# A four-part network on one core: shared gated products moved into the first routing, and the attention's front end reordered

### Which function is being tuned?

```python
x = x + conv0(ln(x))      # A: top 2 of 8 experts, plus a shared network
t = t + ffn0(ln(t))       # B: top 1 of 8 experts
x = x + attention(ln(x))  # C: 12 heads of 16, relative positions
t = t + ffn1(ln(t))       # D: top 2 of 8 experts

# A, the shared network, inner width 512
shared = (gelu(xf @ w1.T + b1) * (xf @ w3.T + b3)) @ w2.T + b2
# C
attn = (q * hd**-0.5) @ k.T
attn = attn + rel_h + rel_w   # rel_h: q times a row table by the key's row, rel_w by its column
out = softmax(attn) @ v
```

### What does the change do?

In stage A the four products of block 0 are put among the last transposes of the front, with filler among the earlier ones. Block 1 goes ahead of `ranks`, blocks 2 to 4 between `ranks` and `table`, blocks 5 to 7 behind it, and the two fillers around the table go. VectorE gates five of the blocks at points inside its routing chain. The weights of the shared output layer have a semaphore of their own.

Ahead of stage C the spreading of the relative tables moves from GpSimd to ScalarE, as twelve scaled copies, and GpSimd clears the ring only after the last normalised tile. One query block runs among the transposes; one key block goes ahead of the relative products and three behind them; keys for half of the tokens are spilled first and the other half after the first ring load; the second half of the values is made between the first scores and the maxima of step 0. The copies out of the banks are divided anew between VectorE and ScalarE.

```diff
-        q_banks, k_banks = bank[2:6], bank[6:8] + bank[0:2]
-        relh_banks, relw_banks = q_banks, k_banks
+        q_banks, k_banks, v_banks = bank[2:6], (bank[6], bank[2], bank[3], bank[4]), (bank[5], bank[0], bank[6], bank[5])
+        relh_banks, relw_banks = bank[2:6], (bank[7], bank[0], bank[1], bank[6])
+        QKV_ORDER = (0, 2, 1, 3)
...
-            sp.dma_start(sw2, a["sw2"].rearrange("(k p) d -> p k d", p=P)).then_inc(shared_in, 16)
+            sp.dma_start(sw2, a["sw2"].rearrange("(k p) d -> p k d", p=P)).then_inc(shared_out_in, 16)
...
             sp.wait_ge(c_q, 4)
-            spill(q_dram[:, 0:HD], q_rel[:, 0])
-            sp.wait_ge(c_k, 4)
-            spill(k_dram, k_all)
+            spill(q_dram[:, 0:HD], q_rel[:, 0], c_spilled)
             sp.wait_ge(c_relh, 8)
-            spill(q_dram[:, HD:2 * HD], q_rel[:, 1])
+            spill(q_dram[:, HD:2 * HD], q_rel[:, 1], c_spilled)
             sp.wait_ge(c_relw, 8)
-            spill(q_dram[:, 2 * HD:3 * HD], q_rel[:, 2])
+            spill(q_dram[:, 2 * HD:3 * HD], q_rel[:, 2], c_spilled)
+            sp.wait_ge(c_k, 2)
+            spill(k_dram[:, :, :, 0:HALF], k_all[:, :, 0:HALF], c_spilled)
...
-            for s in range(RING):
+            augment(0)
+            sp.wait_ge(c_k, 4)
+            spill(k_dram[:, :, :, HALF:TOKENS], k_all[:, :, HALF:TOKENS], c_spilled_late)
+            for s in range(1, RING):
                 augment(s)
+            sp.wait_ge(c_spilled_late, 16)
...
-            pool.wait_ge(rel_in, 32)
-            for m, rows in zip(rel, rel_rows):
-                pool.tensor_tensor(m.rearrange("p a (k r) -> p (a k) r", r=PAIRS),
-                                   rows.rearrange("p (a o) -> p a o", o=1).broadcast_to([CH, SIDE * SIDE, PAIRS]),
-                                   own_pair.rearrange("p (o r) -> p o r", o=1).broadcast_to([CH, SIDE * SIDE, PAIRS]),
-                                   ALU.mult).then_inc(rel_ready, 1)
+            pool.wait_ge(Cn.xn, NT)
 
             link(pool.memset(key_place, 0.0))
...
+            act.wait_ge(attn_zeroed, 1)
+            act.wait_ge(rel_in, 32)
+            act.wait_ge(B.y_ps, B.tiles)
+            for m, rows in zip(rel, rel_rows):
+                for r in range(PAIRS):
+                    last = act.activation(m.rearrange("p a (k r) -> p (a k) r", r=PAIRS)[:, :, r], rows, ACT.Copy, scale=own_pair[:, r:r + 1])
+                last.then_inc(rel_ready, 1)
...
-            for n in range(4):
-                act.wait_ge(c_k_ps, n + 1)
-                act.activation(k_all[:, n // 2, 512 * (n % 2):512 * (n % 2) + 512], k_banks[n][0:CH, :], ACT.Copy,
+            def key_block(i):
+                n = QKV_ORDER[i]
+                act.wait_ge(c_k_ps, i + 1)
+                act.activation(k_all[:, n // 2, HALF * (n % 2):HALF * (n % 2) + HALF], k_banks[i][0:CH, :], ACT.Copy,
                                scale=HD ** -0.5).then_inc(c_k, 1)
-            for g in range(4):
+
+            key_block(0)
+            for g in range(2):
                 act.wait_ge(c_relw_ps, g + 1)
-                src = relw_banks[g][0:CH, :].rearrange("p (x h b y) -> p h x b y", x=4, h=2, b=BATCH)
-                dst = q_rel[:, 2].rearrange("p h (b y x) -> p h x b y", b=BATCH, x=SIDE)
+                src, dst = relw_block(g)
                 for h in range(2):
                     act.activation(dst[:, h, 4 * g:4 * g + 4], src[:, h], ACT.Copy).then_inc(c_relw, 1)
+            for i in range(1, 4):
+                key_block(i)
...
-                        if t % GROUP == GROUP - 1 and t < NT - 1:
+                        if alongside:
+                            alongside(t - 1)
+                        elif t % GROUP == GROUP - 1 and t < NT - 1:
                             keep_warm(between)
...
-            keep_warm(8)
-            front(A, 0)
+            keep_warm(10)
+
+            def shared_product(n, i):
+
+                f, toks = slice(n % 4 * P, n % 4 * P + P), slice(n // 4 * HALF, n // 4 * HALF + HALF)
+                made, w, o = ((shared_gate_ps, sw1, shared_gate_banks[n % 3]), (shared_up_ps, sw3, shared_up_banks[n % 3]))[i // 2]
+                if i % 2 == 0:
+                    pe.matmul(o, w[0:CH, 0, f], xnt_a[0:CH, 0, toks], start=True, stop=False)
+                else:
+                    pe.matmul(o, w[0:CH + 1, 1, f], xnt_a[0:CH + 1, 1, toks], start=False, stop=True).then_inc(made, 1)
 
             def shared_up(n):
-
-                f, toks = slice(n % 4 * P, n % 4 * P + P), slice(n // 4 * HALF, n // 4 * HALF + HALF)
                 if n >= 3:
                     pe.wait_ge(shared_hid, n - 2)
-                for made, w, o in ((shared_gate_ps, sw1, shared_gate_banks[n % 3]), (shared_up_ps, sw3, shared_up_banks[n % 3])):
-                    pe.matmul(o, w[0:CH, 0, f], xnt_a[0:CH, 0, toks], start=True, stop=False)
-                    pe.matmul(o, w[0:CH + 1, 1, f], xnt_a[0:CH + 1, 1, toks], start=False, stop=True).then_inc(made, 1)
-
-            pe.wait_ge(shared_in, 16 * 6)
-
-            shared_up(0)
+                for i in range(4):
+                    shared_product(n, i)
+
+            def beside_front(t):
+
+                if t < NT // 2 - 1:
+                    keep_warm(2)
+                elif t < NT - 1:
+                    if t == NT // 2 - 1:
+                        pe.wait_ge(shared_in, 16 * 4)
+                    shared_product(0, t - NT // 2 + 1)
+
+            front(A, 0, beside_front)
+            shared_up(1)
             ranks(A)
-            for n in range(1, 3):
+            for n in range(2, 5):
                 shared_up(n)
-            keep_warm(18, bank[7])
             table(A)
-            keep_warm(9, bank[6])
-            for n in range(3, 2 * FA // P):
+            for n in range(5, 2 * FA // P):
                 shared_up(n)
             pe.wait_ge(A.row_of, 1)
...
+            def qkv_block(first, n, o):
+                for c in range(2):
+                    rows = CH + c
+                    last = pe.matmul(o[0:CH, :], wqkv[0:rows, c, first + n // 2 * CH:first + n // 2 * CH + CH],
+                                     xnt[0:rows, c, HALF * (n % 2):HALF * (n % 2) + HALF], start=(c == 0), stop=(c == 1))
+                return last
+
+            def query_block(i):
+                qkv_block(0, QKV_ORDER[i], q_banks[i]).then_inc(c_q_ps, 1)
+
+            def key_block(i):
+                qkv_block(C, QKV_ORDER[i], k_banks[i]).then_inc(c_k_ps, 1)
+
+            def value_block(g):
+                for t in range(2 * g, 2 * g + 2):
+                    o, toks = v_banks[g][:, (t % 2) * C:(t % 2 + 1) * C], slice(t * P, (t + 1) * P)
+                    pe.matmul(o, xnt[0:CH, 0, toks], wqkv[0:CH, 0, 2 * C:3 * C], start=True, stop=False)
+                    last = pe.matmul(o, xnt[0:CH + 1, 1, toks], wqkv[0:CH + 1, 1, 2 * C:3 * C], start=False, stop=True)
+                last.then_inc(c_v_ps, 1)
+
+            def rel_block(i, g):
+                by_place = q_rel[:, 0].rearrange("p h (b y x) -> p h b y x", b=BATCH, x=SIDE)
+                for at in range(4 * g, 4 * g + 4):
+                    src = by_place[:, :, :, at, :] if i == 0 else by_place[:, :, :, :, at]
+                    last = pe.matmul((relh_banks, relw_banks)[i][g][0:CH, (at % 4) * P:(at % 4 + 1) * P], rel[i][:, at, :], src,
+                                     start=True, stop=True)
+                last.then_inc((c_relh_ps, c_relw_ps)[i], 1)
+
             for t in range(NT):
-                if t % GROUP == 0 and t > 0:
+                if t == 6:
+                    pe.wait_ge(c_xt, 4)
+                    pe.wait_ge(attn_in, 32)
+                    query_block(0)
+                elif t % GROUP == 0 and t > 0:
                     keep_warm(3)
                 pe.wait_ge(Cn.xn, t + 1)
                 if t >= 2:
                     pe.wait_ge(c_xt, t - 1)
                 transpose_rows(xn[:, t, :], x_ps[t % 2]).then_inc(c_xt_ps, 1)
-            pe.wait_ge(attn_in, 32)
-            for first, banks, made in ((0, q_banks, c_q_ps), (C, k_banks, c_k_ps)):
-                for n in range(4):
-                    toks = slice(512 * (n % 2), 512 * (n % 2) + 512)
-                    if first == 0:
-                        pe.wait_ge(c_xt, 4 * (n % 2) + 4)
-                    o = banks[n][0:CH, :]
-                    for c in range(2):
-                        rows = CH + c
-                        w = wqkv[0:rows, c, first + n // 2 * CH:first + n // 2 * CH + CH]
-                        last = pe.matmul(o, w, xnt[0:rows, c, toks], start=(c == 0), stop=(c == 1))
-                    last.then_inc(made, 1)
-
+            query_block(1)
+            pe.wait_ge(c_xt, 8)
+            query_block(2)
+            query_block(3)
+            key_block(0)
+
+            pe.wait_ge(rel_ready, 2)
             pe.wait_ge(c_q, 4)
-            pe.wait_ge(rel_ready, 2)
-            by_place = q_rel[:, 0].rearrange("p h (b y x) -> p h b y x", b=BATCH, x=SIDE)
```

(126 more changed lines are left out.)

### What did one profiled run look like?

How to read it: one execution, slowest core, us unless ns; L and a number is a source line. 1 busy time by engine, 2 the same in 40 slices (tenths; PEclk the granted TensorE clock), 3 DMA queues, 4 the chain that set the end, 5 groups by cost and what they waited for, 6 DMA issues and landing times.

```text
span 558.2 us, 18419 instructions
## 1 busy us (share of the span) xinstructions
PE 497.8 (89%) x7628; PEld 422.6 (76%) x7628; DVE 294.3 (53%) x743; ACT 161.8 (29%) x276; POOL 193.7 (35%) x308
## 2 busy tenths in 40 slices
PE   6989997999998699998499899999797799999980
PEld 6664887988897699997338766667487799999970
DVE  5442444666556755653812346655258565665544
ACT  2201232434302144340114033433310344344320
POOL 5312035676521545522750000000021554554430
PEclk9999997999999999999788879999999999999995
DMA  8981026766442011113014429991030111111105
GB/s 251 289 234 29 0 79 208 197 190 192 128 129 82 23 31 47 39 31 90 15 58 122 123 95 258 254 241 43 1 114 1 38 32 46 38 42 44 39 23 176
DMA packets 47797, 56.82 MB, mean 102 GB/s; under 512 B 5276, under 2 KB 39710, under 8 KB 47713
## 3 DMA queue, kind: packets, MB, share of 16 engines
q1 hardware_dynamic: 41492, 44.54, 29.2%
q0 software_dynamic: 4992, 10.23, 6.4%
q10 hardware_dynamic: 1232, 0.89, 0.6%
HBM read 42.66 MB, written 12.98 MB: 100 GB/s over the span
## 4 chain that ended last, share of the span: by engine, by line
PE 68%; DVE 11%; DMA 8%; SPq 5%; issue 3%; POOL 2%; DVEq 1%; ACT 0%; POOLq 0%
PE bank L788 20%; PE bank L803 13%; PE bank L949 5%; DMA gather<-x_rows,fetch_row 4%; PE bank L970 4%; PE bank L909 3%; SPq L337 2%; PE bank L985 2%; PE bank L713 2%; PE bank L920 2%; PE bank L871 2%; PE bank L764 2%; PE bank L767 2%; PE bank L849 2%; PE bank L850 2%
## 5 line engine op out<-in xcount | busy, mean ns | idle before, releaser
L788 PE MATMUL bank<-xt,arena 65*64 65x64 f32 (+1 forms) x3712 | 123.4, 222 | 4.0 <-DVE xt L1204 3.1
L788 PEld LDWEIGHTS bank<-xt,arena 128*64 128x64 f32 (+1 forms) x3712 | 121.9, 138 | 6.2 <-DVE xt L1204 3.6
L617 ACT ACTIVATE hidt<-bank 128x384 f32<-128x384 f32 (+1 forms) x104 | 46.8, 450 | 137.4 <-PE bank L788 132.0
L713 PE MATMUL bank<-ident 128*128 128x128 f32 x548 | 68.4, 282 | 6.2 <-POOL token_at L469 4.0
L803 PE MATMUL bank<-w,hidt 128*64 x384 | 72.4, 326 | 0.0
L805 PE MATMUL bank<-arena,hidt 128*64 128x192 f32 x384 | 72.4, 326 | 0.0
L1199 DVE COPY arena<-w 128x768 f32 (+1 forms) x128 | 64.3, 564 | 13.5 <-issue 8.4
L509 POOL DMA_INDIRECT y_rows<-gather,store_row x52 | 62.4, 1201 | 23.7 <-POOL store_row L507 22.3
L713 PEld LDWEIGHTS bank<-ident 128*128 128x128 f32 x548 | 65.0, 196 | 7.3 <-POOL token_at L469 4.0
L499 POOL DMA_INDIRECT gather<-x_rows,fetch_row x52 | 55.6, 1069 | 39.6 <-POOL fetch_row L496 35.7
L1226 DVE TENSOR_TENSOR gather<-bank,w_bias 64x192 f32<-64x192 f32 x64 | 22.7, 355 | 57.7 <-PE bank L805 57.1
(11 more groups left out here) (179 smaller groups left out, 816.5 us busy)
## 6 DMA issues: line engine op xcount, KB each, us to landing
w<-in_w_b SPq DMA_DIRECT2D x8, 576.0 KB
w<-in_w_d SPq DMA_DIRECT2D x8, 576.0 KB
x_rows<-xn SPq DMA_DIRECT2D x20, 192.0 KB, 2.3
arena<-in_fc SPq DMA_DIRECT2D x8, 384.0 KB
w<-in_w_b SPq DMA_DIRECT2D x8, 384.0 KB
w<-in_w_d SPq DMA_DIRECT2D x8, 384.0 KB
xn<-y_rows SPq DMA_DIRECT2D x12, 192.0 KB, 3.2
q_rows<-w SPq DMA_DIRECT2D x3, 768.0 KB, 4.3
```

What stands on the lines that cost most here:

```text
L617: act.activation(hidt[u][:, n * per:(n + 1) * per, :], h_ps[u][n][:, 0:per * P].rearrange("p (k t) -> p k t", t=P), ACT.Gelu).then_inc(s.h ...
L713: pe.matmul(scratch[:, 0:P], ident[:, :], ident[:, :], start=True, stop=True)
L788: last = pe.matmul(h_ps[u][n][g * SEG:(g + 1) * SEG, k * P + half * SEG:k * P + (half + 1) * SEG], s.tile_w[u][half][0:rows, c, f:f + SEG] ...
```

### What were the times without the change?

| | before |
|---|---|
| time, median of 3 (lowest to highest) | 558.42 us (556.75 to 558.55) |
| profiled execution: time, span | 559.85 us, 558.2 us |
| busy: TensorE, VectorE, ScalarE, GpSimd | 89%, 53%, 29%, 35% |
| the chain that ended last, by engine | TensorE 68%, VectorE 11%, DMA 8% |
| queries to DRAM (q_rows, 768 KB), issue to landing | 4.3 us |

### What happened to the run time?

Change in run time: -3.2%.

| | before | changed kernel |
|---|---|---|
| time, median (lowest to highest) | 558.48 us, 4 runs (556.75 to 562.46) | 541.66 us, 4 runs (538.85 to 542.70) |
| profiled execution: time, span | 559.85, 558.2 us | 538.85, 537.1 us |
| busy: TensorE, VectorE, ScalarE, GpSimd | 89%, 53%, 29%, 35% | 90%, 54%, 31%, 34% |

The changed kernel takes 0.9681 of the time before, 95% interval 0.9618 to 0.9745, that is 14 to 21 us less.

A forecast was written before the change was run, and what follows sets the result against it. TensorE was taken to bound both places, in the first by its program order. From 558.4 us, 5.5 us for the earlier experts and 7.5 us net for the attention's front were subtracted, giving about 545.5 us, range 540 to 552.

The forecast's parts named there:

- its largest term: Attention's front: first scores near 308 us instead of 316.36, less 1.5 us for values put later, 7.5 us net.
- GpSimd's product holds VectorE: Attention's front: GpSimd's table product holds VectorE's last two normalisations at 6.00 us for two, where two took 0.66 us.
- Its price of 5 us: Attention's front: tables on ScalarE give back 5 us, all on the path, since the transposes wait for the normalisations.
- The bound on the rest of the attention's front: Before the first scores: relative tables' spill, its landing (4.3 us) and first ring load stay on the path; scores near 308 us.
- 5, 1.7, 5.2 and 4 us: Attention's front: tables on ScalarE, one query block among the transposes, three key blocks and half the values off the path.
- The reordering of queries, keys and values: Attention's front: query block among transposes (1.7 us), three key blocks and half the values off the path (5.2 and 4 us).
- Stage A, 5.5 us: First stage: two of five shared blocks move before the table, which starts near 41.9 us; no second filler; experts 5.5 us earlier.
- The strongest way to a slower kernel, the table beyond 48 us and products at half clock: Slow block 0 and gated blocks delay the table; query, key, relative products lack filler: 561 us; chance of slower 0.03.
- The sum: Whole kernel: 558.4 - 5.5 - 7.5, about 545.5 us, with both gains carried unchanged to the end.

### Why was the prediction right in the total, with its largest term too small?

The main cause of the 17 us (558.48 to 541.66) is that the relative-position tables are no longer spread by GpSimd while VectorE normalises the last two tiles. With nothing but that moved (tables on ScalarE, clearing later), the kernel took 546.71 us, 0.9756 (0.9675 to 0.9838) of the kernel before. The whole attention part took 544.95 us, 0.9722 (0.9640 to 0.9804), and the stage A part alone 552.18 us, 0.9821 (0.9730 to 0.9912). The two parts alone add up to 25 us against 17 us for the whole change; with intervals as wide as these, the whole times say which part is large and no more.

The stretches show what each part does, from VectorE's first addition of the expert results to the first scores, and from there to the last scores (all read from the timelines, in us):

| kernel | to the first scores | first to last scores | sum |
|---|---|---|---|
| before | 53.84 | 73.10 | 126.94 |
| before, with filler in TensorE's two waits | 50.94 | 73.10 | 124.04 |
| before, with the tables moved | 44.47 | 70.18 | 114.65 |
| before, with the whole attention part | 38.51 | 71.85 | 110.36 |
| the changed kernel | 39.17 | 71.89 | 111.06 |

Point by point:

- **GpSimd's product holds VectorE: right as a mechanism.** The two normalisations took 6.00 us beside the product on GpSimd and 0.67 us without it, and TensorE began the queries 5.4 us sooner. The Trainium skill, page "SBUF — State Buffer", section "Who interferes with whom", says that VectorE in a mode with two ports, which `tensor_scalar` can enter, contends with GpSimd: the one that issues first has the shared pair of ports for its whole instruction, and the other is blocked. The trace agrees: GpSimd's first product started at 270.97 us, the normalisation at 271.04 us; the two products took 5.70 us together (to 276.67 us), and the transposes of tiles 6 and 7 started at 274.00 and 277.09 us, one behind each product.
- **Its price of 5 us: too small, and this is the first step that failed.** The tables alone took 12.3 us out of the two stretches (126.94 - 114.65). 5.4 us are VectorE's delay, which the forecast had right. The other 6.9 us are products that had run at half rate and now ran at the fast one: queries and keys took 13.8 us instead of 16.6 (2.8 us); the values 7.0 instead of 8.1 us (1.2 us); and a spell at half rate behind the first scores was gone (2.9 us). The prediction counted the wait and not what stands behind it. That filling the idle wait is enough for the first of the three is shown by a kernel with GpSimd's product left in place and filler in the two waits: VectorE was held for 6.01 us as before, queries and keys took 13.8 us, and the time fell to 0.9918 (0.9886 to 0.9951). Its values still took 8.2 us and its spell among the scores stayed. The second is a matter of where a spell at half rate falls, as the last section shows; whether the tables have anything to do with that, and with the third, is open. So 8.2 us of the 12.3 are shown to come from the tables' wait. The whole time fell by 9 to 18 us, so the other runs probably gained more than these 8.2 us too; by what is not shown.
- **The bound on the rest of the attention's front: wrong, and this is the second step that failed.** The forecast gave TensorE's order 5, 1.7, 5.2 and 4 us, 15.9 us in all, and then held the first scores at about 308 us instead of 316.36, because the relative tables' spill, its landing and the ring load stay on the path. (It wrote 7.5 us net; 8.4 less 1.5 is 6.9.) The first scores came 14.7 us sooner after the first addition (53.84 to 39.17), and 15.3 us with the attention part alone. With the relative products 11.9 us earlier by its own terms, the forecast leaves some 15 us from their end to the scores, an estimate from its numbers; with the attention part alone this took 10.5 us (289.92 to 300.41 us). The chain does limit, but level with TensorE's order: the first scores waited 0.19 us for the ring load, and its last link was the spill of the first half of the keys, not that of the relative tables.
- **The reordering of queries, keys and values: a gain of the forecast's size, by other terms.** Of the forecast 7.5 us it had 2.5 us net. Beyond the tables it took 6.0 us ahead of the scores (44.47 to 38.51) and gave back 1.7 us behind them, 4.3 us net by these traces. The three key blocks did not leave TensorE's way to the scores; they only moved behind the relative products, where they took 6.8 to 7.7 us at partly half rate instead of 5.2. What left it is half of the values (4.3 us) and 24 of the 32 filler products ahead of the scores (2.7 us), while the query block among the transposes made the last of these 1.1 us later. In the whole time the gain can't be resolved: 544.95 against 546.71 us, with intervals that overlap.
- **Stage A, 5.5 us: right within 1.3 us, by the wrong route.** The experts started 6.8 us earlier (70.64 to 63.83 us). It was forecast that block 0 among the transposes runs at the slow rate, the table comes late, at 41.9 us, and fast products stand behind it. In fact TensorE ran at its fast rate from about 10 us on; the table started at 38.1 us, nearly as before, because GpSimd waits until 36.5 us for the store of one empty row, which stands in the DMA queue behind the expert weights (read from the chain of waits; no run moved that store). So the lead was spent in an idle wait of 4.13 us, and the products behind it ran at half rate, 2.8 us. What is left is the two blocks that moved ahead of the table (6.9 us) and the second filler (2.4 us) less that 2.8 us, 6.5 us, and the table's own 0.3 us. Without the added filler the granted clock was 0.50 from 11 to 31.6 us and the forecast sequence came about, table at 42.4 us and no idle wait, and the experts started at 65.3 us. That the wrong route gave the gain within 1.3 us is luck.
- **The strongest way to a slower kernel, the table beyond 48 us and products at half clock: part of it happened, at a price too small to matter.** The table came at 38.1 us. The key products and the products behind the table did run at half rate for some us, which cost 2.5 us (7.7 instead of 5.2) and 2.8 us.
- **The sum.** 13 us were forecast and 16.8 us measured (14 to 21). The two parts shown in the stretches make 6.8 + 15.9 = 22.7 us in the profiled pair, whose spans differ by 21.1 us; this pair lies further apart than the medians. The rest is scatter of stages that the change doesn't touch: from the first expert tile to the addition of stage B's results it was 191.9 us before and 189.8 us after, from the last scores to the end 168.7 and 172.5 us, and with filler in the changed kernel's gap 192.8 and 168.7 us. So single stretches of the trace resolve a microsecond where the whole time does not. With the attention at 15.9 us where 7.5 were forecast, that the time still fell inside 540 to 552 us owes something to luck.

The half rate itself is read as the granted clock. Windows of the kernel before and, below, of the changed kernel (stretch: length, busy TensorE, its weight loads, VectorE, ScalarE, GpSimd, then granted clock, DMA share, GB/s):

```profile
271.00:277.00 6.00, 1.56 (x10) 0.94 (x8) 5.96 (x2) 1.02 (x3) 5.92 (x4) 0.67 0.00 0
277.50:283.40 5.90, 5.90 (x10) 2.06 (x9) 0.69 (x1) 0.38 (x1) 5.12 (x12) 0.52 0.01 1
283.40:294.00 10.60, 10.60 (x26) 4.03 (x25) 2.06 (x3) 1.78 (x3) 3.19 (x8) 1.00 0.25 76
304.50:310.50 6.00, 6.00 (x21) 6.00 (x20) 1.11 (x2) 2.31 (x3) 0.00 (x0) 0.50 0.43 131
```

```profile
34.00:38.00 4.00, 0.00 (x0) 0.00 (x0) 0.69 (x1) 0.00 (x0) 1.40 (x2) 0.91 1.09 345
38.10:43.90 5.80, 5.79 (x23) 2.70 (x24) 1.37 (x7) 0.60 (x1) 2.44 (x4) 0.50 0.19 59
```

0.50 is 1.2 GHz of 2.4. In the kernel before TensorE was busy 1.56 of 6 us, and the clock stood at 0.52 for the 5.9 us behind; in the changed kernel it was idle for 4 us and the clock stood at 0.50 for the 5.8 us behind. The Trainium skill, page "TensorE: Matmul & The Clock Gate", section "HAM oscillation — how this bites in real kernels", tells of a loop whose waits for a DMA between groups of products make each next group start at the low clock. These two stretches agree.

Not every wait was followed by slow products. Ahead of the placement table, in kernels with the old stage A, TensorE waited 3.27 us in the kernel with filler in the attention's two waits, and the 18 filler products behind took 2.25 us, the fast rate; it waited only 2.74 us in the kernel with the tables moved, and the same 18 took 3.17 us. The length of the wait alone does not decide, and what else does was not found.

### What carries over to other kernels?

An idle wait of TensorE costs its own length and can cost products at half rate behind it: read the granted clock of the stretch after each wait, and price the removal of a wait with both (here 5.4 us of delay and 2.8 us of slow products were tied to one wait). Look for GpSimd work on SBUF beside short VectorE operations that others wait for, and move it to ScalarE or behind them. Before pulling work ahead of a step, find what else that step waits for: the lead gained here ran into a small store queued behind large loads. When work is moved to let a DMA chain start sooner, price the chain from where it now starts.

### What did the runs show of the hardware?

The granted clock also fell where TensorE had not been idle at all: in or behind the 64 relative-position products (96 x 96 weights, 128 columns, 10.4 us without a gap). The products behind them ran at 0.50 for 6.0 us in the kernel before, 3.2 us with only the tables moved and some 5 us in the changed kernel, where three key blocks took 7.7 us; it happened in every kernel here, wherever these products stood. So a TensorE that is shown busy is no proof that its clock stays up.

The spell at half clock was about equally long in the first two of these kernels (303.7 to 310.5 us, and 291.8 to 298.6 us with the tables moved), but it began at another place among the relative products. Their windows, first in the kernel before and then with the tables moved (the granted clock is the third figure from the end):

```profile
294.13:304.50 10.37, 10.37 (x65) 9.29 (x64) 3.00 (x8) 3.67 (x7) 0.00 (x0) 0.96 0.50 152
```

```profile
284.63:295.07 10.44, 10.44 (x65) 9.79 (x64) 3.00 (x8) 3.66 (x7) 0.00 (x0) 0.84 0.50 151
```

With only two levels, a mean of 0.96 is some 0.8 us at half clock and 0.84 some 3.3 us, at the end of each stretch. The relative products took 10.4 us in both: this shape lost nothing by the half clock, while the values behind it did. That is where the values' 1.2 us come from.

In the four kernels whose first scores stood behind the old value products, the spell among the first scores was there in three and missing in one (that with the tables moved), at the same sequence of products; what decides that was not found.
